# Context rows packed into 15 full tiles of 128 instead of 16 tiles of 120, with one null key and value

### What does this kernel compute?

```python
# ctx_1024: (16, 120, 512); Wkv: (512, 2048); null_kv: (2, 64); 16 heads of 64
kv = ctx @ Wkv
k, v = jnp.split(kv, 2, axis=-1)                 # each split into 16 heads
nk = jnp.broadcast_to(null_kv[0], (b, HEADS, 1, DIM_HEAD))
nv = jnp.broadcast_to(null_kv[1], (b, HEADS, 1, DIM_HEAD))
k = jnp.concatenate([nk, k], axis=2)             # 121 keys per batch and head
v = jnp.concatenate([nv, v], axis=2)
q = l2norm(q) * q_scale
k = l2norm(k) * k_scale
sim = jnp.einsum('bhid,bhjd->bhij', q, k) * SCALE
attn = softmax(sim)
out = jnp.einsum('bhij,bhjd->bhid', attn, v)
```

### What was edited?

1,920 rows in full tiles.

The 1,920 rows are read as 15 tiles of 128 rows, across the borders of batches. The null value is loaded once into row 120 of the cross phase's staging tile. The null key is made once as a column (its inputs loaded as columns, then a short chain on VectorE and GpSimd) and written once into columns 120 and 121 of the cross phase's key staging tile. The key scratch is laid out as 128 x 8 x 1,920: a store writes 128 x 8 runs of 128 floats where it wrote 128 runs of 976, and a load reads 128 x 8 runs of 120 floats. The zero filling of the padded tiles is gone, the feed-forward weight is loaded one step earlier, and the mean matrix moves into x_in, so the first loads of x wait for the last column mean.

```diff
+CTILES = BATCH * CTX // P
 def program(eng, context, linear, cross, loop=(WARM, NTILES), linear_turn=4):
     c = context(eng)
-    unrolled(c, BATCH, 0, BATCH - 2)
+    unrolled(c, CTILES, 0, CTILES - 2)
     a = linear(eng)
-    unrolled(c, BATCH, BATCH - 2, BATCH)
+    unrolled(c, CTILES, CTILES - 2, CTILES)
     unrolled(a, NTILES, 0, 2, linear_turn)
-    unrolled(c, BATCH, BATCH, BATCH + 2)
+    unrolled(c, CTILES, CTILES, CTILES + 2)
...
# linear attention, SP
+        sp.wait_ge(context["col_mean_full"], context["centred"])
         for p in range(2):
             sp.dma_start(x_t[:, p], x_cols[p]).then_inc(xt_loaded[p], 16)
...
# linear attention, ACT, ahead of the copies of the feed-forward weight (L420)
-                for stores in context["stored"] + context["v_stored"]:
-                    act.wait_ge(stores, 16 * BATCH // 2)
+                for stores in (context["stored"], context["v_stored"]):
+                    for p in range(2):
+                        act.wait_ge(stores[p], 16 * ((CTILES + 1 - p) // 2))
...
# context phase
-    mean_of = sb("c_mean_of", [P, P])
+    mean_of = shared["x_in"][:, 0, 0:P]
-    ctx_in = sb("c_ctx_in", [P, 2, KT, CTX])
+    null_key = col_sum[:, E // 2:E // 2 + D2]
+    null_col = sb("c_null_col", [P, 8])
+    ctx_in = sb("c_ctx_in", [P, 2, KT, P])
-    kt = sb("c_kt", [P, 2, IT, KPAD])
+    kt = sb("c_kt", [P, 2, IT, P])
-    FFN_LOAD = 12
+    FFN_LOAD = 11
+    NULL_KEY = 10
...
# context phase, SP
-        sp.wait_ge(rows_filled, 2)
-        for i in range(2):
-            for src, dst in ((0, k_raw), (1, v)):
-                sp.dma_start(dst[CTX:KEYS, i, :].rearrange("p (h d) -> p h d", d=D2),
-                             null_kv[src:src + 1, :].unsqueeze(1).broadcast_to([1, HEADS, D2])).then_inc(null_loaded, 16)
+        for side in range(2):
+            rows = slice(D2 * side, D2 * side + D2)
+            for i, column in enumerate((null_kv[0], q_scale, k_scale)):
+                sp.dma_start(null_col[rows, i:i + 1], column.unsqueeze(1), allow_slow_non_contiguous=True).then_inc(null_loaded, 16)
...
-                sp.dma_start(keys_out[t.row()], kt[:, t.pair].rearrange("p i n -> p (i n)")).then_inc(stored[t.pair], 16)
+                sp.dma_start(keys_out[:, :, t.row()], kt[:, t.pair]).then_inc(stored[t.pair], 16)
+            if s.base is None and s.off == NULL_KEY - 1:
+                sp.wait_ge(col_mean_full, CENTRED)
+                sp.dma_start(null_key, null_kv[0].partition_broadcast(P)).then_inc(null_loaded, 16)
+            if s.base is None and s.off == NULL_KEY + 2:
+                sp.wait_ge(null_step, 6)
+                sp.dma_start(null_out, null_col[:, 6:8]).then_inc(null_loaded, 16)
...
# context phase, DVE
-        dve.memset(ctx_hi[:].bitcast(F32), 0.0).then_inc(pad_zeroed, 1)
-        dve.memset(ctx_lo[:].bitcast(F32), 0.0).then_inc(pad_zeroed, 1)
...
+            if s.base is None and s.off == NULL_KEY:
+                dve.wait_ge(null_loaded, 112)
+                dve.tensor_tensor(null_key, null_key, null_key, ALU.mult).then_inc(null_norm, 1)
+                dve.wait_ge(null_norm, 1)
+                dve.reduce_sum(null_col[:, 3:4], null_key, AX.X).then_inc(null_norm, 1)
...
# cross attention, SP
+            sp.wait_ge(context["null_stored"], 128)
+            sp.dma_start(kt_stage[:, :, CTX:KPAD], null_in.unsqueeze(1).broadcast_to([P, IT, KPAD - CTX]), allow_slow_non_contiguous=True).then_inc(null_loaded, 16)
+            sp.dma_start(v_stage[CTX:KEYS, :].rearrange("p (h d) -> p h d", d=D2),
+                         null_kv[1:2, :].unsqueeze(1).broadcast_to([1, HEADS, D2])).then_inc(null_loaded, 16)
+            load_keys_values(0)
...
+        def load_keys_values(b):
+            sp.dma_start(kt_stage[:, :, 0:CTX], keys_in[:, :, b]).then_inc(k_loaded, 16)
+            sp.dma_start(v_stage[0:CTX, :], values_in[b]).then_inc(v_loaded, 16)
```

More of the change, by code:

```diff
@@ L185, in program @@
     c = context(eng)
-    unrolled(c, BATCH, 0, BATCH - 2)
+    unrolled(c, CTILES, 0, CTILES - 2)
     a = linear(eng)
-    unrolled(c, BATCH, BATCH - 2, BATCH)
+    unrolled(c, CTILES, CTILES - 2, CTILES)
     unrolled(a, NTILES, 0, 2, linear_turn)
-    unrolled(c, BATCH, BATCH, BATCH + 2)
+    unrolled(c, CTILES, CTILES, CTILES + 2)
     for i in range(2):
         unrolled(a, NTILES, 2 + i, 3 + i, linear_turn)
-        unrolled(c, BATCH, BATCH + 2 + i, BATCH + 3 + i)
+        unrolled(c, CTILES, CTILES + 2 + i, CTILES + 3 + i)
     unrolled(a, NTILES, 4, loop[0], linear_turn)
@@ L327, in step @@
             if s.base is None and s.off == 2:
-                sp.wait_ge(context["proj_full"], 4 * BATCH)
+                sp.wait_ge(context["proj_full"], 4 * CTILES)
                 sp.dma_start(bias[:], bp.partition_broadcast(P)).then_inc(consts_loaded, 16)
@@ L341, in constants @@
         def constants():
-            pool.wait_ge(context["proj_full"], 4 * BATCH)
+            pool.wait_ge(context["proj_full"], 4 * CTILES)
             pool.memset(causal[:], 1.0).then_inc(ones_done, 1)
@@ L575, in transposes @@
             if t.base is None and t.off == 0 and name == "phi_q":
-                pe.wait_ge(context["k_done"], 2 * BATCH)
+                pe.wait_ge(context["k_done"], 2 * CTILES)
             if t.base is None and t.off == NTILES - 1 and name == "yt":
@@ L691, in transpose_ffn_weight @@
         def transpose_ffn_weight():
-            pe.wait_ge(context["v_done"], 2 * BATCH)
-            pe.wait_ge(context["kt_done"], 2 * BATCH)
+            pe.wait_ge(context["v_done"], 2 * CTILES)
+            pe.wait_ge(context["kt_done"], 2 * CTILES)
             for i in range(4):
@@ L709, in linear_attention_phase, with context_phase @@
     return (sync, gpsimd, scalar, vector, tensor), marks
-def context_phase(nc, sem, sb, bank, shared, ctx_t, wkv, null_kv, q_scale, k_scale, keys_out, values_out, w_raw, next_ws, next_hi, next_lo, w_ffn):
+def context_phase(nc, sem, sb, bank, shared, ctx_t, wkv, null_kv, q_scale, k_scale, keys_out, null_out, values_out, w_raw, next_ws, next_hi, next_lo, w_ffn):
     ident, half, eps, minus = shared["ident"], shared["half"], shared["eps"], shared["minus"]
@@ L745, in context_phase @@
     v_stored = [sem(f"c_v_stored{i}") for i in range(2)]
-    rows_filled, consts_loaded, null_loaded = sem("c_rows_filled"), sem("c_consts_loaded"), sem("c_null_loaded")
+    consts_loaded, null_loaded = sem("c_consts_loaded"), sem("c_null_loaded")
+    null_norm, null_step = sem("c_null_norm"), sem("c_null_step")
     eps_done, table_ready = sem("c_eps_done"), sem("c_table_ready")
@@ L752, in context_phase @@
     unit_done, scaled_done, kt_done = sem("c_unit_done"), sem("c_scaled_done"), sem("c_kt_done")
-    pad_zeroed = sem("c_pad_zeroed")
     col_sum_done, col_mean_full, centred_done = sem("c_col_sum_done"), sem("c_col_mean_full"), sem("c_centred_done")
@@ L805, in step @@
             if s.base is None and s.off == FFN_LOAD:
-                sp.wait_ge(w_lo_done, row(2 * KT - 1))
+                sp.wait_ge(w_lo_done, row(2 * KT - 2))
                 sp.dma_start(wf_raw.rearrange("p (t n) -> p t n", t=4), w_ffn.rearrange("(t p) n -> p t n", p=P)).then_inc(wf_loaded, 16)
@@ L810, in step @@
                 sp.wait_ge(v_done, t.count(2, 2))
-                sp.wait_ge(null_loaded, 64)
-                sp.dma_start(values_out[t.row()], v[0:KEYS, t.pair]).then_inc(v_stored[t.pair], 16)
+                sp.dma_start(values_out[t.row()], v[:, t.pair]).then_inc(v_stored[t.pair], 16)
             t = s - LT
@@ L824, in gpsimd @@
         pool.memset(ident[:], 0.0).then_inc(ident_zero, 1)
-        pool.memset(k_raw[:], 1.0).then_inc(rows_filled, 1)
-        pool.memset(v[:], 0.0).then_inc(rows_filled, 1)
         pool.memset(half[:], -0.5).then_inc(consts_done, 1)
         pool.memset(minus[:], -1.0).then_inc(consts_done, 1)
-        pool.memset(mean_of[:], 1.0 / E).then_inc(consts_done, 1)
+        pool.memset(mean_of, 1.0 / E).then_inc(consts_done, 1)
         pool.wait_ge(ident_zero, 1)
@@ L839, in gpsimd, with null_column @@
         pool.wait_ge(scale_done, 2)
+        def null_column():
+            pool.wait_ge(null_norm, 2)
+            pool.tensor_scalar(null_col[:, 3:4], null_col[:, 3:4], 1e-24, None, ALU.max).then_inc(null_step, 1)
+            pool.wait_ge(null_step, 1)
+            pool.tensor_tensor(null_col[:, 4:5], null_col[:, 3:4], half[:, 0:1], ALU.pow).then_inc(null_step, 1)
+            pool.wait_ge(null_step, 2)
+            pool.tensor_tensor(null_col[:, 5:6], null_col[:, 0:1], null_col[:, 4:5], ALU.mult).then_inc(null_step, 1)
+            pool.tensor_tensor(null_col[:, 1:2], null_col[:, 1:2], null_col[:, 2:3], ALU.mult).then_inc(null_step, 1)
+            pool.wait_ge(null_step, 4)
+            pool.tensor_scalar(null_col[:, 1:2], null_col[:, 1:2], SIM_SCALE, None, ALU.mult).then_inc(null_step, 1)
+            pool.wait_ge(null_step, 5)
```

(55 more changed lines are left out.)

### What did one profiled run look like?

The page is one execution under the profiler, slowest core; times in us unless marked ns, Lnnn a source line. Parts: engine busy times, 40 slices in busy tenths (PEclk is TensorE's granted clock), DMA queues, the critical chain, the costliest instruction groups (busy, mean ns, idle before and its releaser), DMA issues. The chain is left out here.

```text
span 2688.3 us, 83112 instructions
## 1 busy us (share of the span) xinstructions
PE 2631.1 (98%) x31126; PEld 2179.6 (81%) x31126; DVE 1690.2 (63%) x3549; ACT 1463.6 (54%) x3850; POOL 1325.9 (49%) x1727
## 2 busy tenths in 40 slices
PE   8998999999999999998899999999999999999997
PEld 6886788888888888887788888888888888888885
DVE  5664554455554455544577777777777777777765
ACT  4434444443334443334677666666667666666662
POOL 3452221112211112213577777777777777777764
PEclk9999999999999999999999999999999999999999
DMA  5443222111112111112111111111111111111100
GB/s 158 130 146 105 79 80 74 65 62 62 62 64 73 66 62 62 62 56 69 55 43 37 53 59 50 50 35 50 50 50 35 52 59 50 50 35 50 50 25 32
DMA packets 88491, 168.73 MB, mean 63 GB/s; under 512 B 17728, under 2 KB 17728, under 8 KB 88032
## 3 DMA queue, kind: packets, MB, share of 16 engines
q1 hardware_dynamic: 88416, 167.76, 19.2%
HBM read 118.25 MB, written 49.48 MB: 62 GB/s over the span
## 5 line engine op out<-in xcount | busy, mean ns | idle before, releaser
L1375 ACT ACTIVATE stage<-bank,b_shift,b_q_inv 128x121 f32<-128x121 f32 x1024 | 450.7, 465 | 65.9 <-DVE b_shift L1533 65.9
L1252 POOL TENSOR_TENSOR stage<-stage,b_inv 128x484 f32<-128x484 f32 x256 | 259.3, 1022 | 292.9 <-DVE b_inv L1542 292.7
L378 POOL TENSOR_TENSOR a_kv_prev<-a_kv_sum,a_own_head 128x132 f32<-128x132 f32 x128 | 54.5, 446 | 705.8 <-DVE a_kv_sum L510 518.1
L1386 ACT ACTIVATE b_pt<-bank 121x512 f32<-121x512 f32 x256 | 139.6, 599 | 198.1 <-PE bank L1571 198.1
L1375 ACT ACTIVATION_READ_ACCUMULATOR stage<-bank,b_shift,b_q_inv 128x1 f32 x1024 | 223.0, 218 | 0.0
L1528 DVE TENSOR_REDUCE b_top<-bank 128x4 f32<-128x484 f32 x256 | 168.5, 658 | 76.4 <-PE bank L1591 76.4
L1270 POOL TENSOR_TENSOR b_q_inv<-b_q_sum,half 128x16 f32<-128x16 f32 x64 | 213.7, 3339 | 0.0
L214 PE MATMUL bank<-wo_hi,b_ot_hi 128*128 128x512 f32 x512 | 213.6, 417 | 0.0
L214 PE MATMUL bank<-b_wq_hi,xt_hi 128*128 128x512 f32 x512 | 212.1, 414 | 0.0
L214 PE MATMUL bank<-wo_hi,b_ot_lo 128*128 128x512 f32 x512 | 203.1, 397 | 0.0
L214 PE MATMUL bank<-wo_lo,b_ot_hi 128*128 128x512 f32 x512 | 201.7, 394 | 0.0
(11 more groups left out here) (205 smaller groups left out, 7548.1 us busy)
## 6 DMA issues: line engine op xcount, KB each, us to landing
x_t<-in_x_cols SPq DMA_DIRECT2D x64, 256.0 KB, 2.7
x_in<-in_x SPq DMA_DIRECT2D x64, 256.0 KB, 3.0
a_x_res<-in_x SPq DMA_DIRECT2D x64, 256.0 KB, 3.4
x_scratch<-a_x_out SPq DMA_DIRECT2D x64, 256.0 KB, 2.0
x_in<-x_scratch SPq DMA_DIRECT2D x64, 256.0 KB, 2.7
b_x_res<-x_scratch SPq DMA_DIRECT2D x64, 256.0 KB, 2.9
out<-b_y_out SPq DMA_DIRECT2D x64, 256.0 KB, 2.0
keys_scratch<-c_kt SPq DMA_DIRECT2D x16, 488.0 KB, 5.9
```

Source lines behind the costliest of these rows:

```text
L378: pool.tensor_tensor(kv_prev[:, 2 * j:2 * j + 2].rearrange("p g (h c) -> p g h c", h=HP), kv_sum[:, j].unsqueeze(2).broadcast_to([P, 2, HP ...
L1252: pool.tensor_tensor(prob[:, t.pair, slots, 0:KEYS], prob[:, t.pair, slots, 0:KEYS], inv[:, t.pair, slots].unsqueeze(2).broadcast_to([P, 4 ...
L1375: act.activation(prob[:, t.pair, n, 0:KEYS], heads.bank(t, f"sim{g}")[:, (n - 4 * g) * KPAD:(n - 4 * g) * KPAD + KEYS], ACT.Exp, bias=shif ...
L1386: act.activation(pt[0:KEYS, 4 * j:4 * j + 4], tr.bank(t, f"pt{j}")[0:KEYS, :].rearrange("p (h c) -> p h c", h=4), ACT.Copy).then_inc(pt_do ...
```

### How fast was the old version?

| what | value |
|---|---|
| median of 3 runs | 2689.34 us (2688.52 to 2690.91) |
| profiled execution | 2690.11 us, span 2688.3 us |
| PE busy in the span | 2631.1 us (98%) |
| context phase, first to last matmul on c_ctx_hi | 6.6 to 201.2 us |
| one matmul of it, recorded duration | 389 ns |
| store of keys, landing min/median/max | 2.9/6.0/7.1 us, 16 stores of 488 KB |
| load of keys in cross attention | 16 loads of 488 KB, median 6.1 us |

### What happened to the run time?

The kernel needs nearly the same time, 0.13% less.

The changed kernel takes 2686.05 us (median; 2681.49 to 2688.47), the kernel before, timed beside it, 2688.47 us (2685.77 to 2692.27). The ratio is 0.9987 with a 95% interval of 0.9981 to 0.9993, so it is faster by 1.9 to 5.1 us. 2678.5 us with a range of 2675 to 2683 had been forecast: the direction is right, the gain is about a third of the forecast by the ratio (0.0013 x 2688 = 3.5 us of 10.8). The profiled execution has a span of 2684.1 us, 4.2 us less than before.

What follows compares the result with a forecast made beforehand. The prediction took TensorE to bound the context phase. From 2689.3 us it took 11.8 for one tile step and added 1 for a later landing of the last key store, giving 2678.5 us, range 2675 to 2683.

Steps and rivals of the forecast that it cites:

- the price of a tile: Context phase, TensorE: a tile's 48 matmuls and 8 transposes cost 11.77 us with 120 or 128 columns holding rows.
- the step lies on the path: Middle of the context phase: TensorE sets the time, so taking out one tile step saves the whole 11.8 us.
- the null key's loads cost nothing: Null key's few small operations on DVE, POOL and the queue, which have a third or more free: nothing counted.
- the removed zero fills save nothing: Ahead of the first tile: removing the zero fills should save nothing, as the first matmul waits for weights.
- The 1 us charged at the handover: Handover after the last key store: 1 us given back for later landing, with stores in 1,024 pieces of 512 bytes.
- The way in which it was to end on the other side: Key stores and loads: small pieces bound transfers, about 13 us a store, time up to 2695 us; slower by over 0.2%: 0.03.

### Why the prediction missed

**The step that failed is the price of a tile.** It was argued that a tile's matmuls cost the same whether 120 or 128 columns hold rows, so the tile keeps its 11.77 us and taking one of 16 out saves 11.8 us. The first half holds: with the context buffers put back on a multiple of 64 bytes, a full tile took 11.78 us in the middle of the phase. But in the kernel as changed it took 12.06 us, because the new tile of 32 bytes for the null column was allocated ahead of the context buffers and, with the other moves, left them 32 bytes past a multiple of 64. TensorE loads those buffers as weights, 48 times a tile, and each matmul step went from 0.227 to 0.233 us. **This is the main cause of the small gain:** over the stretch from the first to the third from last key transposes 3.13 of the 11.77 us were lost to it, and for all 15 tiles 0.29 us make an estimated 4.4 us. It is shown from both sides: with only the order of the allocations put right the changed kernel took 2681.7 us, 0.9963 of the kernel before (0.9949 to 0.9976), where as changed it took 2686.1 us, 0.9987 of it; and with nothing but 32 unused bytes put ahead of its context buffers the kernel before took 12.06 us a tile and 2695.1 us against 2690.4.

**That the step lies on the path** held. TensorE was busy 30.00 of 30 us in the middle of the phase before and after, and with the address right the stretch between the same transposes became 11.86 us shorter. The gain of that kernel, 8.65 us by the medians with an interval of 6.5 to 13.7 us, includes the forecast 11.8. What it lacks of 11.8 in its trace (8.1 us of span) lies in the small losses below, which that kernel has too.

**That the null key's loads cost nothing** was not quite right. Six loads stand ahead of the second context tile in the queue of transfers, where four stood; ScalarE then idled 1.73 us for that tile and TensorE 0.78 us. With the loads two steps later this wait went away, yet the kernel's time did not change measurably (2681.3 against 2681.7 us). The first key transposes came 2.05 us later than before, of which 0.78 is this wait. Another 0.59 us are the longer tiles again: from the end of the wait to the first key transposes TensorE took 22.51 us as changed and 21.92 us with the buffers put right. The start of the first matmul alone moved between 5.90 and 6.85 us from trace to trace, so the rest can't be divided up. **That the removed zero fills save nothing** was right: the first matmul waits for the low part of the weights in both kernels, until 6.59 us before and 6.32 us after.

**The 1 us charged at the handover** came out in size: TensorE's wait for the feed-forward weight went from 0.99 to 1.92 us and ScalarE's for the last key store from 3.95 to 4.92 us. The reason given, stores in small pieces, is not shown by it: with the long pieces of the kernel before and only its buffers moved, the same waits were 2.35 and 5.30 us. From the start of its issue to the copy that waits for it, the last store took 2.93 us before, 3.86 in each of the three traces with small pieces, and 4.28 in that kernel with long ones (4.8 with only its high rows moved).

**A loss that no term had** is 1.36 us between the last two key transposes. TensorE idles some 3.2 us there for the first linear-attention tile, and the granted clock falls afterwards. Before, the stretches of 5 us around it read (TensorE's busy us, clock, DMA share, GB/s):

```profile
210.00:215.00 5.00, 1.84 (x13) 0.92 0.26 93
215.00:220.00 5.00, 5.00 (x21) 0.74 0.58 205
```

and after the change, around the same work:

```profile
203.00:208.00 5.00, 2.13 (x14) 0.92 0.48 167
208.00:213.00 5.00, 4.70 (x13) 0.50 0.42 109
213.00:218.00 5.00, 5.00 (x23) 0.90 0.27 103
```

0.50 is the lower of the clock's two levels, 1.2 of 2.4 GHz, and it lasted longer here. The change does not force this: from the first transposes after that idle time to the next ones the kernels took 4.56 us before, 5.90 us as changed, 6.03 us with the buffers put right, and 4.84 us with the null loads later too; the kernel before took 4.83 us with its context buffers moved and 5.67 us with its high rows alone moved. What decides it in a given execution stays open.

**The way in which it was to end on the other side**, small pieces that bound the transfers at 13 us a store, did not come about: the median store landed in 4.6 us, 5.9 before. The Trainium skill, in "DMA: Bandwidth & Descriptors" (Specifications), gives 512 bytes as the least size for full rate. The stores' runs of 512 bytes are at it and the loads' runs of 480 bytes are under it; the loads landed in 6.0 us for 480 KB where runs of 3,904 bytes took 6.1 us for 488 KB, some 80 GB/s either way, so this case shows no cost of the shorter runs.

### What carries over to other kernels?

When a change adds or removes a buffer, look at where every buffer behind it now starts: here 32 bytes ahead of a tile that TensorE loads as weights took back some 4 us of the 11.8 us that the change was to save, and no wait in the profile shows it. Put small odd-sized tiles behind the matmul operands. When a step is taken out of a loop that one engine bounds, measure the pitch of the steps that remain, by the starts of the same instruction, before looking for new waits.

### What did the runs show of the hardware?

A float32 stream of weight loads and 512-column matmuls ran at 0.227 us a step with the weights' buffer on a multiple of 64 bytes and at 0.233 us with it 32 bytes past one, at a granted clock of 1.00 in both. The weight load's own record did not change (188 ns median); the longer time appears in the matmul (389 to 396 ns). The context buffers on a multiple of 64 were on a multiple of 128 as well. The one exception is the low rows, 64 bytes past a multiple of 128, when only the high rows were moved (0.21 us a tile); that 64 is enough rests on that trace. The eight key transposes of a tile showed no such price: their buffer, too, was 32 bytes off in the kernel with the context buffers put right, and the tile took 11.78 us against 11.77. Other offsets and the mechanism were not tried.

The moving operand's address was not changed either, but the cross phase of every kernel has a hint on it. The output and feed-forward weights, which TensorE streams there, lie 32 bytes past a multiple of 64, and the operands that it loads lie on one; the query weights and their loaded operands both lie on one. Six steps at the end of a chain of 12 matmuls took 1.36 us on the query weights and 1.40 us on the feed-forward weights, before the change:

```profile
2001.08 0.40 PE L214 MATMUL bank<-b_wq_hi,xt_lo 128*128 128x512 f32 x1
...
2002.44 0.39 PE L214 MATMUL bank<-b_wq_hi,xt_lo 128*128 128x512 f32 x1
...
2013.77 0.39 PE L214 MATMUL bank<-wf_hi,b_xdt_lo 128*128 128x512 f32 x1
...
2015.17 0.39 PE L214 MATMUL bank<-wf_hi,b_xdt_lo 128*128 128x512 f32 x1
```

From its second matmul to its last such a chain took 2.29 against 2.33 us, and TensorE was busy 1200.00 of 1200 us read from that phase. An estimate for three such chains (two of the output, one of the feed-forward layer) in each of 64 tiles is some 8 us. No run moved these weights, so their address as the cause is not shown.

The Trainium skill, in "SBUF — State Buffer" (Operand start alignment), has an operand start at a multiple of its element size, 4 bytes for float32. The runs here agree that an operand 32 bytes past a multiple of 64 may be used; its price was about 6 ns a step.

The Trainium skill, in "TensorE: Matmul & The Clock Gate" (Back-to-back issue gap), has the gap of an isolated matmul at the full clock as its columns over 2.4 plus 2.5 ns, and for a stream of weight loads and matmuls of 512 columns about 131 ns a matmul; an estimate from the first for 512 columns is 215.8 ns. The measured steps, 227 and 233 ns with a weight load for each matmul, lie above both, and the measurement decides.
